# Four heads in four row groups in the second attention: both pairs for the maximum, four scores, then values

## What was changed

`attend` is called for the causal attention only, and the full one gets its own function, `attend_full`. The stage before stores the operands by head, 24 rows each (three parts of 8), and head j's rows lie at partitions 32j to 32j+23 of one tile, with the negated maximum at row 32j+24 of q against ones in k. Work comes in pairs: two heads' maximum products go to a pair of banks and one reduction takes both. The rings are now 2 pairs of banks for work, 3 banks for scores. The reciprocals of a group are made in one piece at step 2 of the next, its outputs at steps 5 and 6. In each step TensorE makes the work first, then four scores, then the values of the step before.

```diff
-        attend(nc, "f", False, s["q2h"], s["q2l"], s["k2h"], s["k2l"], s["v2"], s["y2"],
-               float(HD2) ** -0.5, t, c)
+        attend_full(nc, s["q2"], s["k2"], s["v2"], s["y2"], float(HD2) ** -0.5, t, c)
...
+def attend_full(nc, q_d, k_d, v_d, y_d, scale, t, c):
+    PAIRS = [(i, kk, p) for i in range(NT) for kk in range(NC) for p in (1, 0)]
+    NPAIR = len(PAIRS)
+    TILES = [(ch, kt) for ch in range(NC) for kt in range(NT)]
+    NK = len(TILES)
+    EARLY = 3
+    AHEAD = 2 * EARLY
+    NB, NS, NP, NW = 3, 3, 4, 2
+    ROWS = 3 * HD2
+    AT_TURN, AT_DEN, AT_REC = NK - EARLY, 2, 5
...
+    def units(s, k):
...
+        if k < AT_TURN and first:
+            here += [("pair", 1, AHEAD + 2 * k), ("pair", 1, AHEAD + 2 * k + 1)]
+        if k >= AT_TURN and second:
+            here += [("pair", 2, 2 * (k - AT_TURN)), ("pair", 2, 2 * (k - AT_TURN) + 1)]
+        if k == AT_TURN and first:
+            here.append(("turn", 1, 0))
+        if not (isinstance(s, int) and s == 0):
+            if k == AT_DEN:
+                here.append(("den", -1, 0))
+            if AT_REC <= k < AT_REC + NC:
+                here.append(("rec", -1, k - AT_REC))
+        return here
...
+        ps_w = ctx.enter_context(nc.psum_tensor("f_ps_w", [P, NW, 2, HALF], F32))
+        ps_s = ctx.enter_context(nc.psum_tensor("f_ps_s", [P, NS, HALF], F32))
+        ps_o = ctx.enter_context(nc.psum_tensor("f_ps_o", [P, HALF], F32))
...
+            def load(g, buf):
+                for j in range(GH):
+                    own = slice(R * j, R * j + ROWS)
+                    sp.dma_start(q[buf][own, :].bitcast(F32), q_d[g, j]).then_inc(operands_in[buf], 16)
+                    sp.dma_start(k_[buf][own, :].bitcast(F32), k_d[g, j]).then_inc(operands_in[buf], 16)
...
+            def max_pair(w, bank, buf, n):
+                i, kk, p = PAIRS[n]
+                wait_from(pe, work_free, w - NW + 1)
+                for h in range(2):
+                    own = slice(R * (2 * p + h), R * (2 * p + h) + ROWS)
+                    last = pe.matmul(ps_w[:, bank, h, :], q[buf][own, i * P:(i + 1) * P],
+                                     k_[buf][own, kk * HALF:(kk + 1) * HALF], start=True, stop=True)
+                last.then_inc(work_full, 1)
...
+            def score(s, buf, k, j):
+                ch, kt = TILES[k]
+                slot = (buf * GH * NK + GH * k + j) % NS
+                own = slice(R * j, R * j + ROWS + 1)
+                wait_from(pe, exp_done, s * GH * NK + GH * k + j - NS + 1)
+                pe.matmul(ps_s[:, slot, :], k_[buf][own, kt * P:(kt + 1) * P],
+                          q[buf][own, ch * HALF:(ch + 1) * HALF], start=True, stop=True).then_inc(scores_ready, 1)
...
+                    for u in here:
+                        unit(*u)
+                    for j in range(GH):
+                        score(s, buf, k, j)
+                    if k > 0:
+                        values(s, buf, rnd, k - 1)
+                    elif not (isinstance(s, int) and s == 0):
+                        values(s - 1, *ahead(buf, rnd, -1), NK - 1)
...
+                dve.reduce_max(part_max[:, i, 2 * p:2 * p + 2, kk], ps_w[:, bank, :, :], AX.X).then_inc(work_free, 1)
...
-                for i, (dh, dl) in enumerate((("q2h", "q2l"), ("k2h", "k2l"))):
+                for i, (dst, parts) in enumerate((("q2", (hi, hi, lo)), ("k2", (hi, lo, hi)))):
                     hold(sp, lo_ready, NQ * b + NC * (i + 1), weights_in, 16 * NWT)
-                    for dst, src in ((dh, hi), (dl, lo)):
-                        sp.dma_start(s[dst].rearrange("(b g) r l -> b (g r) l", g=NG)[b],
+                    heads = s[dst].rearrange("(b g) j r l -> b (g j) r l", g=NG)[b]
+                    for n, src in enumerate(parts):
+                        sp.dma_start(heads[:, n * HD2:(n + 1) * HD2, :],
                                      src[:, i, :].bitcast(F32)).then_inc(qk_out, 16)
```

More of the change, by code:

```diff
@@ L122, in build @@
             "y1": dram("y1", (GROUPS, P, L)),
-            "q2h": dram("q2h", (GROUPS, R, L)), "q2l": dram("q2l", (GROUPS, R, L)),
-            "k2h": dram("k2h", (GROUPS, R, L)), "k2l": dram("k2l", (GROUPS, R, L)),
+            "q2": dram("q2", (GROUPS, GH, 3 * HD2, L)), "k2": dram("k2", (GROUPS, GH, 3 * HD2, L)),
             "v2": dram("v2", (GROUPS, P, NT, GH, R)),
@@ L979, in _, with base, numbered, sb @@
             divide(base + 1, (base + 1) % NW, s, s // NB, 1)
+def attend_full(nc, q_d, k_d, v_d, y_d, scale, t, c):
[8 more added lines that the diff above has]
+    AT_TURN, AT_DEN, AT_REC = NK - EARLY, 2, 5
+    PER = NPAIR + 4
+    HEAD = NPAIR + 1 + AHEAD
+    NLOAD = 2 * GH
+    assert NPAIR == 2 * NK and PER % NW == 0 and 4 * NK * NB % NS == 0
+    def base(s):
+        if isinstance(s, int) and s == 0:
+            return HEAD
+        if isinstance(s, int) and s == GROUPS:
+            return PER + PER * (GROUPS - 2) + (PER - AHEAD) + 3
+        if isinstance(s, int) and s == GROUPS - 1:
+            return PER + PER * (GROUPS - 2) + (PER - AHEAD)
+        return PER + PER * s
+    def units(s, k):
+        here = []
+        first, second = (not (isinstance(s, int) and s + n >= GROUPS) for n in (1, 2))
+        if k < AT_TURN and first:
[10 more added lines that the diff above has]
+        return here
+    def numbered(s):
+        n, out = 0, []
+        for k in range(NK):
+            here = units(s, k)
+            out.append([(n + i, *u) for i, u in enumerate(here)])
+            n += len(here)
+        return out
+    with ExitStack() as ctx:
+        def sb(name, shape, dt=F32):
+            return ctx.enter_context(nc.sbuf_tensor(f"f_{name}", shape, dt))
+        def sem(name):
+            return ctx.enter_context(nc.semaphore(f"f_{name}"))
+        q = [sb(f"q{i}", [P, L], F32R) for i in range(NB)]
+        k_ = [sb(f"k{i}", [P, L], F32R) for i in range(NB)]
+        v = [sb(f"v{i}", [P, NT, GH * R]) for i in range(NB)]
+        probs = sb("probs", [P, NP, GH, HALF])
+        raw = sb("raw", [P, NC, HALF])
+        y = sb("y", [P, NC, HALF])
+        rec = sb("rec", [P, NT, GH])
+        wide = sb("wide", [P, NT, GH, R])
+        part_max = sb("part_max", [P, NT, GH, NC])
+        neg_max = sb("neg_max", [P, NT, GH])
+        rows = sb("rows", [GH, NC, HALF], F32R)
+        ps_w = ctx.enter_context(nc.psum_tensor("f_ps_w", [P, NW, 2, HALF], F32))
+        ps_s = ctx.enter_context(nc.psum_tensor("f_ps_s", [P, NS, HALF], F32))
+        ps_o = ctx.enter_context(nc.psum_tensor("f_ps_o", [P, HALF], F32))
+        ones_set = sem("ones_set")
+        operands_in = [sem(f"operands_in{i}") for i in range(NB)]
+        v_in = [sem(f"v_in{i}") for i in range(NB)]
+        work_full = sem("work_full")
+        work_free = sem("work_free")
+        neg_ready = sem("neg_ready")
+        rows_ready = sem("rows_ready")
+        max_in = sem("max_in")
+        scores_ready = sem("scores_ready")
+        exp_done = sem("exp_done")
+        pv_done = sem("pv_done")
+        raw_ready = sem("raw_ready")
+        rec_ready = sem("rec_ready")
+        wide_ready = sem("wide_ready")
+        y_ready = sem("y_ready")
+        y_out = [sem(f"y_out{i}") for i in range(NC)]
+        block = ctx.enter_context(nc.Block())
+        def run_steps(eng, step):
+            step(0, 0, 0)
+            step(1, 1, 0)
+            with eng.Fori(0, (GROUPS - 4) // NB) as it:
+                step(it * NB + 2, 2, it)
+                step(it * NB + 3, 0, it + 1)
+                step(it * NB + 4, 1, it + 1)
+            for s in range(GROUPS - 2, GROUPS):
+                step(s, s % NB, s // NB)
+        def ahead(buf, rnd, n):
+            return (buf + n) % NB, rnd + (buf + n) // NB
+        def exists(s):
+            return not (isinstance(s, int) and s >= GROUPS)
+        @block.sync
+        def _(sp):
+            def load(g, buf):
[3 more added lines that the diff above has]
+                    sp.dma_start(k_[buf][own, :].bitcast(F32), k_d[g, j]).then_inc(operands_in[buf], 16)
+            def load_v(g, buf):
+                sp.dma_start(v[buf][:, :, :], v_d[g].rearrange("p t j r -> p t (j r)")).then_inc(v_in[buf], 16)
+            def place_max(g, buf):
+                hold(sp, rows_ready, g + 1, ones_set, NB, 0)
+                sp.dma_start(q[buf][ROWS:P:R, :].bitcast(F32),
+                             rows[:, :, :].bitcast(F32).rearrange("j c n -> j (c n)")).then_inc(max_in, 16)
+            def store(s, ch):
+                hold(sp, y_ready, s * NC + ch + 1, ones_set, NB, 0)
+                sp.dma_start(y_d[s][:, ch * HALF:(ch + 1) * HALF], y[:, ch, :]).then_inc(y_out[ch], 16)
+            def step(s, buf, rnd):
+                if exists(s + 2):
+                    if not (isinstance(s, int) and s == 0):
+                        hold(sp, scores_ready, s * GH * NK, ones_set, NB, 0)
+                    load(s + 2, (buf + 2) % NB)
+                    if not (isinstance(s, int) and s == 0):
```

(191 more changed lines are left out.)

## The computation

```python
q = (x @ Wq + bq).reshape(bsz, seq, H, HD).transpose(0, 2, 1, 3)
k = (x @ Wk + bk).reshape(bsz, seq, H, HD).transpose(0, 2, 1, 3)
v = (x @ Wv + bv).reshape(bsz, seq, H, HD).transpose(0, 2, 1, 3)
q = q * cos + _rotate_half(q) * sin
k = k * cos + _rotate_half(k) * sin
scores = jnp.einsum('bhqd,bhkd->bhqk', q, k) / sqrt(HD)
attn = jax.nn.softmax(scores, axis=-1)
ao = jnp.einsum('bhqk,bhkd->bhqd', attn, v)
```

## The kernel as it stood

| | |
|---|---|
| Median time | 2500.67 us |
| Profiled execution, span | 2500.3 us |
| TensorE busy (share) | 2251.1 us (90%) |
| VectorE busy | 1644.8 us (66%) |
| ScalarE busy | 1248.9 us (50%) |
| TensorE, VectorE, ScalarE busy in 1500 to 1900 us | 395.31, 315.35, 253.60 us |
| Granted TensorE clock in 1500 to 1900 us | 1.00 |
| `f_part_max` reductions, whole kernel | 1024, 633.5 us |
| `f_probs` exponentials, whole kernel | 1024, 535.6 us |

### Profiler output for the unedited kernel

One profiled execution on the slowest core, in us unless ns is written; L12 is line 12 of the kernel. 1 busy time (PEld: TensorE's weight loads), 2 busy tenths in 40 slices (PEclk: granted clock), 3 DMA queues, 4 the chain that ended last, 5 costly groups with the idle time before them and its releaser, 6 DMA issues. The chain is left out here.

```text
span 2500.3 us, 44151 instructions
## 1 busy us (share of the span) xinstructions
PE 2251.1 (90%) x13136; PEld 1398.2 (56%) x13136; DVE 1644.8 (66%) x3593; ACT 1248.9 (50%) x2333; POOL 597.7 (24%) x616
## 2 busy tenths in 40 slices
PE   5659999989999975659999999999999879999998
PEld 3235555555555535425555555555555369998997
DVE  3468886877868835768777777777777223444443
ACT  2215554544545540125666566666666635555554
POOL 0006775866767770110000000000000000000000
PEclk8759998999989977758999999999999979999999
DMA  6751131131113004740111101011100120011100
GB/s 184 243 135 43 48 78 45 48 81 45 48 50 77 14 19 174 285 131 5 42 39 35 31 31 35 31 49 34 35 31 10 39 90 22 31 35 35 31 9 14
DMA packets 66698, 153.92 MB, mean 62 GB/s; under 512 B 8508, under 2 KB 26052, under 8 KB 65924
## 3 DMA queue, kind: packets, MB, share of 16 engines
q1 hardware_dynamic: 66440, 150.75, 20.4%
HBM read 87.54 MB, written 62.91 MB: 60 GB/s over the span
## 5 line engine op out<-in xcount | busy, mean ns | idle before, releaser
L893 DVE TENSOR_REDUCE f_part_max<-f_ps_w 128x1 f32<-128x512 f32 x1024 | 633.5, 682 | 165.0 <-PE f_ps_w L693 165.0
L872 ACT ACTIVATE f_probs<-f_ps_s 128x512 f32<-128x512 f32 x1024 | 535.6, 603 | 311.9 <-PE f_ps_s L746 309.1
L872 ACT ACTIVATE a_probs<-a_ps_s 128x512 f32<-128x512 f32 (+3 forms) x768 | 352.7, 491 | 393.2 <-PE a_ps_s L748 247.2
L893 DVE TENSOR_REDUCE a_part_max<-a_ps_w 128x1 f32<-128x512 f32 (+3 forms) x768 | 386.4, 549 | 131.2 <-PE a_ps_w L695 104.3
L693 PE MATMUL f_ps_w<-f_many,f_one 96*128 96x512 f32 x1024 | 425.2, 433 | 26.5 <-DMA f_many<-k2h 26.5
L746 PE MATMUL f_ps_s<-f_one,f_many 100*128 100x512 f32 x1024 | 423.9, 426 | 5.6 <-issue 4.8
L593 POOL TENSOR_TENSOR a_sums<-a_sums,a_probs 128x512 f32<-128x512 f32 (+3 forms) x384 | 375.5, 1009 | 29.7 <-ACT a_probs L872 29.0
L746 PEld LDWEIGHTS f_ps_s<-f_one,f_many 100*128 100x128 f32 x1024 | 191.5, 191 | 251.1 <-ACT f_probs L872 138.4
L746 PE MATMUL a_ps_s<-a_many,a_one 97*128 97x512 f32 (+3 forms) x768 | 312.4, 427 | 17.1 <-issue 11.4
L693 PE MATMUL a_ps_w<-a_one,a_many 96*128 96x512 f32 (+3 forms) x768 | 297.8, 427 | 31.1 <-DMA a_one<-k1h 20.8
L766 PE MATMUL f_ps_o<-f_probs,f_v 128*32 128x512 f32 x2048 | 273.6, 606 | 0.5 <-ACT f_probs L872 0.5
(11 more groups left out here) (184 smaller groups left out, 2264.5 us busy)
## 6 DMA issues: line engine op xcount, KB each, us to landing
a_many<-q1h SPq DMA_DIRECT2D x32, 512.0 KB, 6.7
q1h<-q_hi SPq DMA_DIRECT2D x16, 512.0 KB, 2.7
q1l<-q_lo SPq DMA_DIRECT2D x16, 512.0 KB, 4.0
a_many<-q1l SPq DMA_DIRECT2D x16, 512.0 KB, 8.6
y<-a_y SPq DMA_DIRECT2D x32, 256.0 KB, 2.0
m_y<-y SPq DMA_DIRECT2D x4, 2048.0 KB, 8.0
v<-m_v_ext SPq DMA_DIRECT2D x4, 2048.0 KB, 8.2
f_v<-v SPq DMA_DIRECT2D x16, 512.0 KB, 3.4
```

Source lines behind the costliest of these rows:

```text
L872: nc.scalar.activation(probs[:, k % NP, j, lo:HALF], ps_s[:, (GH * k + j) % NS, lo:HALF], ACT.Exp, scale=scale).then_inc(exp_done, 1)
L893: dve.reduce_max(part_max[:, i, j, kk:kk + 1], ps_w[:, bank, 0:width], AX.X).then_inc(work_free, 1)
```

## Timing with the edit

New time over old: 1.1962, so slower.

The kernel with the change takes 2990.03 us median (2985.73 to 2992.53, 4 runs) against 2502.01 us for the kernel before beside it: ratio 1.1962, 95% interval 1.1939 to 1.1985. It is slower by 488 us, and the profiled execution spans 2983.9 us against 2500.3 us.

The account below looks back on a forecast made before the run. TensorE was taken to bound the second attention: 15 groups at about 51.5 us gain 49 us, the last group loses 4 us, the head gains 3 us; a gain of 45 to 50 us gives 2455 us, range 2400 to 2600 us.

Parts of the forecast that it names:

- The clock, the step that failed: Second attention: every distance of the sum taken at full clock, a step 2.7 us, the kernel 2455 us.
- the strongest way to lose: Second attention staying at half clock: step about 4.2 us, kernel about 2850 us; chance of any slower kernel 0.24.
- What holds the clock down: TensorE's steps in the second attention: products side by side and gaps before the fourth score may keep half clock.
- Reading the stretch ahead of the first step: Head of the second attention: half clock in the records while TensorE issued against a VectorE that set the pace.
- Row groups run side by side: Maximum products of different heads on TensorE run beside each other; the next pairs take 0.25 to 0.45 us.
- One wait binds the order: Fourth score waits for the first exponential, 0.54 us to its start plus 0.52 us; 2.35 us pass before next pairs.
- The reductions: VectorE, each step: four reductions of 0.62 us become two of about 1.15 us, which would allow 2.3 us a step.
- The gain at full clock: Second attention: a group falls 3.3 us to about 51.5 us, 49 us over 15 groups; whole gain 45 to 50 us.
- four units of transposes with their waits: Ahead of the scores in each group on TensorE: 4.4 us of waits and 3.8 us of transposes.

## Afterwards

### Why the prediction was wrong

The forecast was 2455 us in a range of 2400 to 2600 us; the kernel with the change took 2990.03 us against 2502.01 us before. The main cause is TensorE's granted clock, which is 0.50 (1.2 GHz) through the second attention where it was 0.99 before. The products of q and k are 24 or 25 rows high after the change, 96 or 100 before. In the four kernels that made all of them at 24 or 25 rows the clock stayed at 0.50 or fell back to it. With the four scores of a step alone made over 128 rows, it was 0.96 and the kernel took 2588.65 us, 401 us less, though these scores no longer overlap.

- **The clock, the step that failed.** The sum took every distance at full clock and set half clock aside as the strongest way to lose, with 2850 us if it lasted and a chance of 0.24 for any loss. The half clock was named as a danger, with its weight too low and its causes not the deciding ones (next point). The step was put at 4.2 us under it and is 4.50 us; the value products were put at 2 us and take 1.87 us.
- **What holds the clock down.** The prediction named products side by side and gaps before the fourth score. Neither is needed for it. With the values moved ahead of the fourth score TensorE was busy 89% and the clock stayed 0.50 (2817.14 us). With all products of q and k from one row group, 25 rows high and in series, TensorE was busy 98% over 400 us, and the clock was still 0.50 (3263.92 us, one run). With the same order and the products over 128 rows it was 0.99 at 88% (2665.83 us, one run). A burst of 40 full products ahead of the first step brought 1.00, and it was 0.50 again before the first value products ran (3011.78 us). So a stage that merely started at half clock wasn't the trap.
- **Reading the stretch ahead of the first step.** There only the first group's maximum products are made. The prediction drew its warning from it, where the clock before was 0.50 at 95% busy (23.75 of 25 us), and laid it to VectorE's pace. Those 96-row products stood 0.60 us apart, and the clock rose once products followed 0.43 us apart in the first steps (0.75 in 1140 to 1145 us). But VectorE's pace doesn't force half clock either: with 128-row products there, two in 1.13 us with a wait of 0.40 us for VectorE, the clock was 1.00. The 25-row products don't bring it up even back to back, and the rows that the prediction rested on hold no product so low.
- **Row groups run side by side: right.** Both pairs of maximum products took 0.34 us at full clock, behind the burst (expected 0.25 to 0.45 us), and 0.59 us at half clock. By the Trainium skill (TensorE: Matmul & The Clock Gate, The mechanism, under "What overlaps and what doesn't") the loads of weights for different row groups overlap products in flight, while products start and end in order. The trace agrees on the loads: those for the four maximum products ran from 1516.13 to 1516.42 us, and the first product started at 1516.14 us. That products end in order no run here shows.
- **One wait binds the order: right.** With three score banks the fourth score waits for the first exponential. It comes 1.08 us after the first score at full clock (0.54 + 0.52 us expected), 1.32 us at half clock. Moving the values ahead of it took 173 us off the change (2990.03 to 2817.14 us).
- **The reductions: nearly right.** A reduction of a pair takes 1.18 us in a row (2.35 us for two), forecast 1.15 us, and doesn't bind: VectorE idled 620 us before them in the kernel with the change.
- **The gain at full clock was too large as well.** The forecast put a group of 16 steps at 51.5 us: 2.7 us a step, and 8.2 us for four units of transposes with their waits. The step from measured distances is 0.34 + 1.08 + 0.41 + 1.00 = 2.83 us. The transposes were sized rightly: in the kernel with 128-row scores a group at 1.00 throughout took 56.8 us, 8.0 us more than 16 steps of 3.05 us. An estimate from these is 16 x 2.83 + 8.0 = 53.3 us, against 54.3 us before: 15 us less over fifteen groups, where the forecast had 49 us. Stretches at half clock such as that kernel still had (58.5 us a group on average, 1.7 us more) would use it up. So at full clock too the change would have gained little: most of the overlap is paid back by the wait for the first exponential. This is an estimate; no kernel here ran the whole change at full clock.

By the Trainium skill (TensorE: Matmul & The Clock Gate, What's actually happening) the half clock is TensorE's default and activity releases it. The trace agrees that it is a matter of what TensorE does, 0.50 or 0.96 with one edit to the scores, but the busy share of the profile isn't a measure of it: 98% had 0.50 and 84% had 0.96.

Not tried was the whole change with the full clock held in another way, nor heights between 25 and 128 rows in series. So the runs show that the low height of these products decides the clock in this mix of work; they don't show at which height it turns.

### What to carry to other kernels

Packing small products into row groups shortens their streaming (here four in 0.59 us rather than 1.88 us at half clock), but the rest of TensorE's work may have to pay for it at half clock: here the untouched value products went from 1.0 to 1.87 us a step. Before such a packing, write down what the step costs at each of the two clocks, and take the granted clock of a stretch with similar products as the first thing to measure, not the busy share. Padding a product's rows with zeros isn't always waste: the kernel before, with 96 and 100 rows mostly padding, ran at 0.99. And when several heads share a ring with fewer banks than heads, look at what stands behind the last of them in TensorE's order.

### What the runs showed of the hardware

- Products of 24 and 25 rows, back to back in one row group, with 128-row value products in every step: granted clock 0.50, TensorE 98% busy (391.94 of 400 us). The same order with products of 128 rows: 0.99, 88% busy (352.35 of 400 us).
- Products of 128 rows, two in 1.13 us with 0.40 us of waiting for VectorE: clock 1.00 at 68% busy (3.39 of 5 us). Products of 96 rows, 0.60 us apart: 0.50 at 95% busy (23.75 of 25 us).
- A burst of 40 products of 128 rows brought 1.00. Behind it, with 24- and 25-row products alone and waits of 0.68 and 0.63 us, the clock fell (0.98 in 1155 to 1160 us, 0.50 in 1160 to 1180 us).
- Four products of 24 rows in four row groups pass in 0.34 us at full and 0.59 us at half clock, loads included; four in series in one row group at half clock take 1.88 us (1526.49 to 1528.37 us).
